# A new order of stages, on all five engines, in the last phase of a four-layer graph kernel

### What is the reference?

```python
x = x + _L0_gnn_ref(_layernorm(x), adj, ...)
x = x + _L0_ffn_ref(_layernorm(x), ...)          # experts
x = x + _L1_gnn_ref(_layernorm(x), adj, ...)     # "second graph layer"
x = x + _L1_ffn_ref(_layernorm(x), ...)          # "slicing layer", the last one

# _L1_ffn_ref (H, P, G, NS, K = 8, 64, 64, 64, 3)
fx = (x @ W_fx.T + b_fx)...; xm = (x @ W_x.T + b_x)...
sw = softmax((xm @ W_slice.T + b_slice) / temp)                  # membership of nodes in slices
st = einsum('bhnc,bhng->bhgc', fx, sw) / (sw.sum(2) + 1e-05)[..., None]
ot = _hydra(st, ...)
out = einsum('bhgc,bhng->bhnc', ot, sw)...
return out @ out_w.T + out_b

# _hydra, on the 64 slices of each graph
zxbcdt = u @ in_w.T                              # z (512), xBC (640), dt (16)
dt = softplus(dt + dt_bias)
xBC = silu(conv_3_taps(xBC) + conv_b)
dA = exp(dt * -exp(A_log))
y = scan forward and backward over the slices (dA, dt, B, C, x) + x * (x @ fcD_w.T + Dp)
yg = y * silu(z); yg = yg * rsqrt(mean(yg ** 2) + 1e-05) * norm_w
return yg @ out_w.T
```

### What does the change do?

Each engine's list of stages in the last phase is replaced by another. The stages, their code and their instructions are the same, and so are the lists of the first phase and of the sync engine.

```diff
--- before.py
+++ after.py
@@ -1002,25 +1002,25 @@
 
 
 LAST_ORDER = {
-    "tensor": """Fa-0 Fa-1 Fa-2 Fb-0 C3' C4' Fc-0 Fb-1 Fa-3 Ft-0 C6' Fc-1 Ft-1 C8' Fb-2 Ft-2 Fc-2 Fb-3 C12' Fc-3 Fa-0' DT Fa-1'
-        X-0 Ft-3 Fa-2' Fb-0' X-1 Fb-1' X-2 Ft-0' Fc-0' X-3 X-4 Ft-1' Fa-3' DA Fb-2' Sm-0 Sx-0 Fc-1' Sx-1 Ft-2' Sm-1 Sx-2
-        Sx-3 Sm-2 Fb-3' Z-0 Ft-3' Fc-2' Z-1 Sa-0 Fc-3' Z-2 Sm-3 Sa-1 Sb-0 X-0' Z-3 Sb-1 Sc-0 Sa-2 DT' X-1' Sc-1 Sd-0
-        X-2' Se-0 Sb-2 X-3' Sa-3 Sc-2 X-4' Sd-1 DA' Sg-0 Sd-2 Se-1 Sx-0' Sm-0' Sb-3 Sx-1' Sx-2' Sa-0' Sm-1' Sc-3 Z-0'
-        Sd-3 Se-2 Sg-1 Se-3 Sg-2 Sa-1' Sx-3' Sg-3 Sm-2' Sb-0' Z-1' Sa-2' Sb-1' Sc-0' Z-2' Sc-1' Sd-0' Sm-3' Sa-3' Sb-2'
-        Se-0' Sd-1' Sg-0' Sc-2' Z-3' Sb-3' Se-1' Sd-2' Sc-3' Sg-1' Se-2' Sd-3' Sg-2' Se-3' Sg-3'""",
-    "scalar": """Fa-0 Fe-0 Fe-1 Fa-1 C3' Fa-2 Fc-0 Fe-2 C6' Fa-3 Ft-0 C7' Fe-3 Ft-1 Fc-1 C8' Ft-2 Fc-2 C12' Fc-3 Fa-0' Fe-0' DT
-        Fe-1' Fa-1' X-0 Ft-3 Xs-0 Fa-2' X-1 De X-2 Ft-0' Fe-2' Fc-0' Xs-1 Xs-2 X-3 X-4 Ft-1' Xs-3 DA Xs-4 Fa-3' Fe-3'
-        Sx-0 Sx-1 Ft-2' Sx-2 Sx-3 Fc-1' Ft-3' Fc-2' Z-0 Z-1 Fc-3' Z-2 X-0' Z-3 Sq-0 Sc-0 DT' Xs-0' Sc-1 Sq-1 X-1' Sd-0
-        X-2' Se-0 Xs-1' Sc-2 Xs-2' X-3' De' X-4' Sd-1 Xs-3' DA' Xs-4' Sq-2 Sx-0' Sx-1' Se-1 Sx-2' Sq-3 Sd-2 Sc-3 Sd-3
-        Se-2 Se-3 Z-0' Sx-3' Sq-0' Z-1' Sc-0' Sc-1' Sd-0' Z-2' Sq-1' Se-0' Sc-2' Sd-1' Z-3' Sq-2' Se-1' Sq-3' Sc-3'
+    "tensor": """Fa-0 Fa-1 Fa-2 Fb-0 C3' C4' Fb-1 Fc-0 C6' Ft-0 Ft-1 Fa-3 Fb-2 C8' Fc-1 Ft-2 Fb-3 Fc-2 Fc-3 Ft-3 C12' DT Fa-0'
+        X-0 X-1 X-2 Fa-1' Fa-2' Fb-0' X-3 Fc-0' Fb-1' X-4 Ft-0' Fa-3' Ft-1' DA Sx-0 Sx-1 Sx-2 Sm-0 Fb-2' Sm-1 Fc-1'
+        Ft-2' Z-0 Fb-3' Fc-2' Sm-2 Sx-3 Ft-3' Fc-3' Sm-3 Sa-0 Z-1 Z-2 Sa-1 Sb-0 Z-3 DT' Sa-2 Sc-0 Sb-1 X-0' X-1' Sa-3
+        Sb-2 Sc-1 Sd-0 X-2' X-3' Se-0 Sd-1 Sc-2 X-4' Sg-0 Se-1 DA' Sb-3 Sd-2 Sm-0' Sx-0' Sc-3 Sg-1 Sm-1' Sx-1' Sa-0'
+        Se-2 Sd-3 Sx-2' Sg-2 Se-3 Sx-3' Sa-1' Sg-3 Z-0' Sb-0' Sa-2' Z-1' Sc-0' Sm-2' Sb-1' Z-2' Z-3' Sm-3' Sa-3' Sc-1'
+        Sd-0' Sb-2' Se-0' Sd-1' Sg-0' Sc-2' Sb-3' Se-1' Sd-2' Sc-3' Sg-1' Se-2' Sd-3' Sg-2' Se-3' Sg-3'""",
+    "scalar": """Fa-0 Fe-0 Fa-1 Fe-1 C3' Fa-2 C6' Fc-0 Fe-2 Ft-0 Ft-1 C7' Fe-3 Fa-3 C8' Fc-1 Ft-2 Fc-2 Fc-3 C12' DT X-0 Fa-0'
+        Fe-0' Xs-0 X-1 X-2 Fa-1' Fe-1' Ft-3 De Fa-2' Fe-2' Xs-1 Fc-0' X-3 Xs-2 X-4 Ft-0' Xs-3 Xs-4 DA Sx-0 Ft-1' Sx-1
+        Fa-3' Fe-3' Sx-2 Ft-2' Fc-1' Fc-2' Sx-3 Ft-3' Fc-3' Z-0 Z-1 Sq-0 Z-2 Sc-0 Z-3 DT' X-0' X-1' Sc-1 Xs-0' Xs-1'
+        X-2' Sd-0 Sq-1 X-3' Xs-2' Se-0 De' Sc-2 Sd-1 X-4' Xs-3' Xs-4' DA' Sq-2 Sq-3 Se-1 Sx-0' Sc-3 Sd-2 Se-2 Sx-1' Sd-3
+        Se-3 Sx-2' Z-0' Sx-3' Sc-0' Z-1' Sq-0' Sq-1' Z-2' Sc-1' Z-3' Sd-0' Se-0' Sq-2' Sd-1' Sc-2' Sq-3' Se-1' Sc-3'
         Sd-2' Se-2' Sd-3' Se-3'""",
-    "gpsimd": """C1' Fe-0 Fe-1 Fe-2 Fe-3 C10' Fe-0' Fe-1' Pd-0 Fe-2' Fe-3' Sb-0 Pd-1 Sb-1 Pd-2 Pd-3 Sq-0 Sb-2 Sb-3 Sq-1 Sq-2 Sq-3
-        Sb-0' Pd-0' Pd-1' Pd-2' Sb-1' Pd-3' Sb-2' Sq-0' Sb-3' Sq-1' Sq-2' Sq-3'""",
-    "vector": """C0' C1' Fa-0 Wz-0 C2' C4' Fa-1 Fe-0 Wz-1 Fe-1 Fb-0 Fa-2 C5' Fc-0 Fb-1 Fa-3 C7' Fe-2 Fe-3 Fb-2 C9' Fc-1 C10' C11'
-        Fc-2 Fb-3 C12' Fc-3 Fa-0' DT Fa-1' D1 Fe-0' Fe-1' X-0 Fb-0' D2 Fb-1' X-1 Fa-2' X-2 Fe-2' Fc-0' D3 X-3 X-4 Fa-3'
-        Fb-2' Sm-0 Fe-3' Sm-1 Sm-2 Fc-1' Fb-3' Fc-2' Sa-0 Fc-3' Sm-3 Sa-1 Sy-0 Sy-1 X-0' DT' Sc-0 Sa-2 Sc-1 D1' X-1'
-        X-2' Sy-2 D2' Sc-2 X-3' D3' X-4' Sg-0 Sa-3 Sm-0' Sy-3 Sm-1' Sc-3 Sa-0' Sg-1 Sg-2 Sg-3 Sa-1' Sy-0' Sm-2' Sy-1'
-        Sc-0' Sa-2' Sc-1' Sm-3' Sa-3' Sy-2' Sg-0' Sc-2' Sy-3' Sc-3' Sg-1' Sg-2' Sg-3'""",
+    "gpsimd": """C1' Fe-0 Fe-1 Fe-2 Fe-3 C10' Pd-0 Fe-0' Pd-1 Fe-1' Fe-2' Fe-3' Pd-2 Sb-0 Sb-1 Sb-2 Sq-0 Sb-3 Pd-3 Sq-1 Sq-2 Sq-3
+        Pd-0' Pd-1' Sb-0' Sb-1' Pd-2' Sq-0' Sq-1' Pd-3' Sb-2' Sq-2' Sb-3' Sq-3'""",
+    "vector": """C0' C4' Fa-0 Wz-0 Fa-1 C1' Fe-0 Wz-1 C2' Fe-1 Fb-0 C5' Fb-1 Fa-2 C7' Fc-0 Fe-2 Fa-3 Fb-2 Fe-3 C9' Fc-1 C10' Fb-3
+        Fc-2 C11' Fc-3 C12' DT Fa-0' D1 X-0 Fe-0' D2 Fa-1' X-1 Fe-1' Fa-2' Fb-0' X-2 D3 Fb-1' Fc-0' X-3 X-4 Fe-2' Fa-3'
+        Sm-0 Fb-2' Fe-3' Fc-1' Sm-1 Fb-3' Sm-2 Fc-2' Sa-0 Fc-3' Sm-3 Sy-0 Sa-1 DT' Sa-2 Sy-1 Sc-0 X-0' D1' Sc-1 X-1' D2'
+        Sy-2 X-2' X-3' Sa-3 Sc-2 D3' Sg-0 X-4' Sy-3 Sm-0' Sg-1 Sc-3 Sa-0' Sg-2 Sg-3 Sm-1' Sa-1' Sy-0' Sm-2' Sa-2' Sc-0'
+        Sy-1' Sm-3' Sc-1' Sa-3' Sy-2' Sg-0' Sc-2' Sy-3' Sc-3' Sg-1' Sg-2' Sg-3'""",
     "sync": """Cs DA Cs' DA' Sg-0 Sg-1 Sg-2 Sg-3 Sg-0' Sg-1' Sg-2' Sg-3'""",
 }
```

### What does the profiler show before the change?

One profiled execution on the slowest core, in us unless ns is written; L12 is line 12 of the kernel. 1 busy time (PEld: TensorE's weight loads), 2 busy tenths in 40 slices (PEclk: granted clock), 3 DMA queues, 4 the chain that ended last, 5 costly groups with the idle time before them and its releaser, 6 DMA issues.

```text
span 322.4 us, 7410 instructions; the slowest of 8 cores (318.8 to 322.4 us)
## 1 busy us (share of the span) xinstructions
PE 285.7 (89%) x2857; PEld 188.7 (59%) x2894; DVE 244.1 (76%) x624; ACT 204.0 (63%) x366; POOL 100.6 (31%) x113
## 2 busy tenths in 40 slices
PE   7778799889989999896576599989999999999996
PEld 3444385866766658674255365485555466666564
DVE  5385887889999684897998789984979984699520
ACT  1400999999999999995357385894246564322331
POOL 5340722427604004314213123132071214533210
PEclk9976999999999999999999999999999999999999
DMA  4993162030141000000000000000000000000000
GB/s 106 207 243 87 59 212 66 11 124 2 35 127 57 2 3 2 1 2 0 2 0 3 0 2 19 0 8 2 1 2 18 0 5 14 16 11 2 8 12 16
DMA packets 8618, 12.00 MB, mean 37 GB/s; under 512 B 3771, under 2 KB 5317, under 8 KB 8582
## 3 DMA queue, kind: packets, MB, share of 16 engines
q1 hardware_dynamic: 8582, 11.51, 13.1%
HBM read 10.62 MB, written 0.52 MB: 35 GB/s over the span
## 4 chain that ended last, share of the span: by engine, by line
PE 31%; DVE 12%; issue 5%; POOL 2%; ACT 1%; SPq 1%; DMA 1%; ACTq 0%; POOLq 0%; DVEq 0%
PE bank L1062 6%; PE bank L1063 6%; PE bank L1061 5%; PE bank L1242 2%; PE bank L1285 2%; PE bank L1299 2%; POOL swbd L1425 1%; PE bank L1222 1%; PE bank L1259 1%; PE bank L1191 1%; DVE cv L1555 1%; DVE U L1492 1%; DVE rowmax_d L1458 1%; SPq L1648 1%; PE bank L1126 1%
## 5 line engine op out<-in xcount | busy, mean ns | idle before, releaser
L743 DVE TENSOR_TENSOR g_lo<-bank,g_hi 128x512 bf16<-128x512 f32 x72 | 46.5, 682 | 9.4 <-ACT bank L643 9.0
L642 ACT ACTIVATE g_hi<-bank,b 128x512 bf16<-128x512 f32 x72 | 51.2, 711 | 1.7 <-PE bank L526 1.2
L539 PE MATMUL bank<-w_hi,g_hi 128*128 128x128 bf16 x288 | 49.1, 219 | 0.7 <-DVE g_lo L743 0.5
L643 ACT ACTIVATE bank<-bank,b 128x512 f32<-128x512 f32 x72 | 49.6, 689 | 0.0
L541 PE MATMUL bank<-w_hi,g_lo 128*128 128x128 bf16 x288 | 49.1, 219 | 0.0
L540 PE MATMUL bank<-w_lo,g_hi 128*128 128x128 bf16 x288 | 49.1, 219 | 0.0
L539 PEld LDWEIGHTS bank<-w_hi,g_hi 128*128 128x128 bf16 x288 | 28.2, 98 | 2.3 <-DVE g_lo L743 0.8
L525 PE MATMUL bank<-h2lo,w_hi 128*128 128x512 bf16 x71 | 26.9, 379 | 2.9 <-DVE g_lo L743 2.2
L540 PEld LDWEIGHTS bank<-w_lo,g_hi 128*128 128x128 bf16 x288 | 28.2, 98 | 1.2
L541 PEld LDWEIGHTS bank<-w_hi,g_lo 128*128 128x128 bf16 x288 | 28.2, 98 | 0.0
L425 POOL TENSOR_TENSOR w_lo<-w_stage,w_hi 128x1024 bf16<-128x1024 f32 x9 | 19.5, 2173 | 25.6 <-DVE w_hi L876 25.4
(11 more groups left out here) (295 smaller groups left out, 702.8 us busy)
## 6 DMA issues: line engine op xcount, KB each, us to landing
w_stage<-in_experts SPq DMA_DIRECT2D x9, 512.0 KB, 4.3
inw_stage<-in_in_wT SPq DMA_DIRECT2D x4, 584.0 KB, 6.5
wo_stage<-in_hy_outT SPq DMA_DIRECT2D x4, 256.0 KB, 5.2
X<-in_x SPq DMA_DIRECT2D x2, 256.0 KB, 5.2
out_x<-X SPq DMA_DIRECT2D x8, 64.0 KB, 1.6
adj_a<-in_adj SPq DMA_DIRECT2D x1, 256.0 KB, 4.0
W_x<-in_W_x SPq DMA_DIRECT2D x1, 256.0 KB
adj_c<-in_adj SPq DMA_DIRECT2D x1, 256.0 KB, 7.5
```

Of the source, the lines that this page charges most:

```text
L539: pe.matmul(out, m.g_hi[e % 3][:, k, tok(t)], m.w_hi[:, e, d], start=(k == 0), stop=False)
L642: act.activation(m.g_hi[e % 3][:, k, :], psH[k][:], ACT.Gelu, bias=bias)
L643: act.activation(psH[k][:], psH[k][:], ACT.Gelu, bias=bias).then_inc(c.gelu, 1)
L743: dve.tensor_tensor(m.g_lo[e % 3][:, k, :], psH[k][:], m.g_hi[e % 3][:, k, :], ALU.subtract).then_inc(p.lo, 1)
```

### How long did it take before?

| | us |
|---|---|
| time, median of 3 runs | 326.64 (323.52 to 326.77) |
| the profiled execution | 324.1 |
| its span on the slowest core | 322.4 |
| TensorE busy | 285.7 (89%) |
| VectorE busy | 244.1 (76%) |
| ScalarE busy | 204.0 (63%) |
| GpSimd busy | 100.6 (31%) |

### What was expected?

VectorE's program order was taken to bound about 151 to 185 us, full TensorE the rest. 2.6 us off the path, about 0.4 us more behind, net 2.2 us passed to the end: 324.2 us expected, between 319.8 and 328.2.

### Did it help?

Run time went up by 0.67%.

| | before | changed |
|---|---|---|
| time, median of 20 runs each, us | 325.33 | 327.06 |
| ratio to before, 95% interval | | 1.0067 (1.004 to 1.0093) |
| span of the profiled execution, slowest core, us | 322.4 | 324.1 |
| TensorE / VectorE busy, us | 285.7 / 244.1 | 291.8 / 242.7 |

The kernel became about 2.2 us slower (0.0067 of 325.33). Ratios and averages over executions leave out those few in which the cores of one die ran visibly longer at a lower clock.

The account below looks back on a forecast made before the run.

Parts of the forecast that it names:

- the gate at DT: At the fourth UT_lo, ahead of the small projection: 1.12 + 0.68 + 0.77 = 2.6 us off the path.
- VectorE's wait of 1.12 us for rstd_c: Before VectorE's normalisation: covered by U of tile 3 and UT_lo of tile 2, 1.12 us off the path.
- h3lo subtraction: On VectorE, ahead of the fourth UT_lo: put behind it, 0.68 us off the path.
- TensorE is full from DT on, so the gain passes to the end.: From the 64-column projection at 185 us on: TensorE full, so the net 2.2 us passes to the end.
- this term: Behind the gate on TensorE: tile 4's projection added, tile 3's membership transposes moved ahead, about 0.4 us more behind.
- The other side that was named: Behind the gate: VectorE nearly full, three chunks back to back, TensorE waits some 6 us: 330 us; slower by over 1%: 0.17.

### Why was the prediction wrong?

The prediction said: VectorE's results reach the gate at DT (the small projection that needs all four transposed tiles) 2.6 us earlier; TensorE is full from there on; so 2.2 us of that reach the end. The first statement held, the second was wrong, and the costs of the new order were missed or set too low. Below, times are counted from the start of the phase that changed, "the head" is each engine's list up to DT, and "the tail" is what follows.

**The gate came earlier as forecast.** On cores whose clock never fell DT started 31.66 us after the phase's start instead of 34.21, 2.55 us earlier for 2.6 forecast. The order covers VectorE's wait of 1.12 us for rstd_c and puts its h3lo subtraction (0.68 us) behind the fourth UT_lo (the lo part of the last transposed tile).

**The step that failed: "TensorE is full from DT on, so the gain passes to the end."** It was read from busy shares of 9.5 to 9.8 us in 10. But DA (the transpose of the step sizes), 25 us further on, where TensorE has done the same set of stages in both orders, came at 58.80 us instead of 58.91: of 2.55 us, 0.11 were left. Windows from the phase's start to DT and from DT to DA, before:

```profile
148.04:182.25 34.21, 21.61 (x243) 14.27 (x243) 29.45 (x85) 16.36 (x33) 8.43 (x12) 1.00 0.00 1
182.25:206.95 24.70, 24.14 (x220) 13.64 (x219) 22.26 (x60) 18.32 (x28) 6.67 (x5) 1.00 0.03 7
```

and changed:

```profile
147.62:179.28 31.66, 20.62 (x244) 14.99 (x244) 28.78 (x82) 15.72 (x33) 8.25 (x12) 1.00 0.00 1
179.28:206.42 27.14, 24.86 (x216) 13.34 (x217) 23.75 (x61) 18.23 (x28) 6.54 (x6) 1.00 0.03 6
```

The first figure behind the comma is TensorE, the third VectorE. Before, TensorE was indeed full from DT to DA, 24.14 of 24.70 us, without a wait over 0.25 us. In the changed kernel the stretch took 2.44 us longer. 0.72 us of that is TensorE work that now stands behind DT (the projection of tile 4, less the transposes that went ahead); the prediction put this term at 0.4 us. 1.72 us is idle time, in a wait of 1.80 us for em_d and one of 0.42 us for swT. A stretch that is full when it starts late needn't be full when it starts early: its inputs have to come earlier too.

**One input came later.** The prediction counted the h3lo subtraction, pushed behind the fourth UT_lo, as 0.68 us gained. But h3lo is what the projection of tile 4 (Fa-0') needs. VectorE turns the scores of that projection into em_d, and only then is their PSUM bank free for the projection of tile 5. The trace of the kernel with the new order up to DT and the old one behind it shows this path best, since behind DT it differs from the kernel before only in the few stages that changed sides. VectorE before (core 2, the phase starts at 148.04 us), then with the new order up to DT (core 3, start 147.20, with TensorE's wait):

```profile
179.39 0.68 DVE L328 TENSOR_TENSOR h3lo<-bank,h3hi 127x512 bf16<-127x512 f32 x1
182.16 0.69 DVE L1463 TENSOR_TENSOR em_d<-bank,rowmax_d 128x512 f32<-128x512 f32 x1
184.30 0.69 DVE L1458 TENSOR_REDUCE rowmax_d<-bank 128x8 f32<-128x512 f32 x1
```

```profile
179.43 0.69 DVE L328 TENSOR_TENSOR h3lo<-bank,h3hi 127x512 bf16<-127x512 f32 x1 [0.62 <-ACT h3hi L277]
181.77 0.69 DVE L1465 TENSOR_TENSOR em_d<-bank,rowmax_d 128x512 f32<-128x512 f32 x1
182.61 0.38 PE L1063 MATMUL bank<-weff_hi,h3hi 128*128 128x512 bf16 x1 [0.95 <-DVE em_d L1465]
183.45 0.69 DVE L1460 TENSOR_REDUCE rowmax_d<-bank 128x8 f32<-128x512 f32 x1 [0.99 <-PE bank L1065]
```

Counted from the phase's start, h3lo moved from 31.35 to 32.23 us and em_d from 34.12 to 34.57. TensorE waited 0.95 us for it, began the projection of tile 5 at 35.41 us as before (35.42), and VectorE took up its scores at 36.25 us instead of 36.26. From there to DA every VectorE instruction of the two kernels starts at the same time within 0.02 us. The gain was gone 4.6 us behind DT. That the two paths met so closely is chance. No run put h3lo or the projection of tile 4 back ahead alone, so it is read from the trace, and not shown by an experiment, that this path took the gain.

**What holds the stretch behind that.** With the new head, the old tail and six of seven polynomial steps of the softplus stage D2 left out, 1.56 us less VectorE work, DA came 0.91 us and the end 1.25 us earlier than without that cut, though TensorE's work was unchanged. D2 stands some 45 us after the start, where both kernels are already level, so this isn't where the gain went. It shows that VectorE (busy 52 of the 59 us up to DA, TensorE 46) also slows TensorE there, in small waits that a share of 9.5 in 10 doesn't show.

**Main cause of the slowdown: the new order behind DT.** Behind the old order up to DT it made the kernel 329.02 us long (ratio 1.0116) and cost 3.15 us on a core at full clock (phase 174.71 us against 171.56), 1.93 of them ahead of DA and 1.22 behind. The converse, the new order up to DT with the old one behind it, was level with the kernel before (325.28 us, ratio 1.0009; phase 171.50). In the changed kernel the earlier DT makes good what the new tail costs ahead of DA (58.80 us against 60.84 with the old order up to DT), and the cost behind DA is left.

**Ahead of DA, waits moved from engine to engine.** The new tail sends three convolution chunks in a row, with D2 ahead of the next softmax on VectorE and Pd-0, which needs D2, ahead of the memberships on GpSimd. TensorE waited 1.80 us for em_d. Taking this wait away by an earlier projection brought one of 3.59 us for GpSimd and a lower clock behind it (DA at 61.25 us). Moving GpSimd's stage as well brought one of 2.57 us for ScalarE (58.55 us). Moving that one brought 0.99 and 1.32 us for VectorE (59.02 us), and 0.71 us for h3lo, which the move itself had put off. In the changed kernel 1.56 us less VectorE work gave only 0.29 us. Several limits lie close together here, and no single one was shown to be the cause.

**Behind DA the new order costs 1.2 us on every core.** From DA to the end a core at full clock took 113.88 us against 112.65 before. It took 113.87 with the new tail behind the old head, and 112.60 with the old tail behind the new head. So it belongs to the new tail, whatever stands ahead. Since the gain at DT had been used up at DA, this stood alone: phase 172.68 against 171.56. Which stages in it cost the time wasn't found. It isn't one wait: besides one of 0.69 us at the last tile, which both kernels have, the changed kernel shows none over 0.31 us behind DA on TensorE. The windows from DA to the end, before and changed, show TensorE busy 1.06 us longer with the same matmuls, so the loss is spread over many short stretches:

```profile
206.95:319.61 112.66, 108.55 (x1096) 67.47 (x1096) 75.87 (x152) 49.46 (x87) 34.09 (x39) 1.00 0.03 8
```

```profile
206.42:320.28 113.86, 109.61 (x1097) 67.54 (x1096) 74.84 (x153) 50.24 (x88) 31.86 (x38) 1.00 0.03 8
```

**A smaller part: the lowered clock now lands on the path.** Over the eight cores of the profiled executions the phase took 171.8 us on average before and 173.8 changed, 2.1 us more, which is about the measured 2.2. The cores at full clock account for 1.1 us. The rest is three cores at 175.4 to 176.3 us, which reached DT only 34.3 to 35.1 us after the start. Windows of TensorE alone (`--engine PE`: busy, clock, DMA share, GB/s), first core 1 before, whose DT came at 34.26 us all the same, then core 4 of the changed kernel, whose DT came at 35.07:

```profile
175.00:180.00 5.00, 4.78 (x44) 0.50 0.01 2
```

```profile
165.00:170.00 5.00, 4.62 (x36) 0.66 0.02 3
...
175.00:180.00 5.00, 2.57 (x27) 0.60 0.00 0
```

At half the clock (1.2 instead of 2.4 GHz) the six cores before that were below full clock ahead of DT lost 0 to 0.6 us at DT, because TensorE waited for VectorE anyway. In the new order VectorE waits for TensorE there. VectorE's and TensorE's timeline on a low-clock core (core 3), then VectorE's on one at full clock (core 2):

```profile
169.74 0.69 DVE L1458 TENSOR_REDUCE rowmax_d<-bank 128x8 f32<-128x512 f32 x1 [1.94 <-PE bank L1063]
...
166.62 1.81 PE L1126 MATMUL bank<-ident,swbd 128*128 128x128 f32 x8 [1.88 <-ACT swT L1330]
```

```profile
167.34 0.69 DVE L1458 TENSOR_REDUCE rowmax_d<-bank 128x8 f32<-128x512 f32 x1 [0.55 <-PE bank L1063]
```

The clock was low right after a wait of 1.88 us of TensorE, but the cores at full clock had the same wait, so what makes it fall on one core and not on another stays open. In each of eight profiled executions with the new head, at least three cores reached DT over 1 us late. The old order isn't immune: one core of the kernel with the old head and the new tail reached it at 36.80 instead of 34.20 us. Over the executions compared, a core whose mean clock was 0.01 lower took 2.8 us longer in the changed kernel (19 executions) and 1.4 us before (35).

How large this part is follows from the kernel with the new order up to DT and the old one behind it, whose cores at full clock are level with those before. The mean span of all eight cores was 320.5 us in 14 executions before and 321.1 us in 11 of that kernel, side by side on one chip, and 322.5 us in 19 of the changed one, measured at another time. So about 0.6 us goes with the clock and about 1.5 us with the new tail. No run held the clock fixed, so this split is an estimate.

**The other side that was named** was nearly right in kind: VectorE at 9.59 of 10 us, three chunks back to back, TensorE waiting. It was priced at 6 us, where the new tail cost 1.9 us ahead of DA and 1.2 us behind it. The lowered clock wasn't in the prediction at all, though the trace before holds it as cores with a mean clock of 0.968 to 0.989. The forecast of 324.2 us also started from 326.64 us, the median of three executions, which lay 1.3 us above that of 20 (325.33); and 326.64 less 2.2 is 324.4 us, not 324.2.

### What carries over to other kernels?

A stretch in which TensorE is busy 9.5 of 10 us isn't proof that an earlier start passes to its end. Ask of every input of that stretch whether it comes earlier too, above all of what was pushed behind the first gate to open it, and compare two traces at common points where the same work is done. When every engine has a fixed list, a wait removed by moving one stage tends to come back at the next engine, so a new list has to be judged by such points in all engines together. A stretch in which other engines wait for TensorE is open to its lowered clock, and on eight cores the slowest one counts.

### What did the runs show of the hardware?

VectorE's addition of two SBUF tensors took 0.68 us before and 1.42 us in the changed kernel, both on a core at full clock. In the changed order GpSimd's membership product runs at that time (VectorE first, then GpSimd):

```profile
171.95 1.42 DVE L316 TENSOR_TENSOR X<-z_c,X 128x512 f32<-128x512 f32 x1
```

```profile
171.27 1.54 POOL L1425 TENSOR_TENSOR swbd<-em_d,rden_d 64x512 f32<-64x512 f32 x1 [3.58 <-DVE rden_d L1472]
```

GpSimd ended at 172.81 us, VectorE 0.56 us later, as if the addition had stood still until GpSimd was done. It is 0.74 of the 0.83 us by which VectorE's busy time up to DA grew. GpSimd's own product took 1.54 us here, where VectorE's half of it had begun 0.04 us before, and 1.04 us in the kernel with an earlier projection, where VectorE stood idle for all but 0.07 us of it. The Trainium skill, page "SBUF — State Buffer", section "SBUF: two separate sides", says that a VectorE operation with two SBUF inputs and a GpSimd operation that reads SBUF share one pair of ports, and that whichever starts first holds it for its whole instruction; this trace agrees with its 1.42 against 0.68 us.

A single wait of 3.59 us of TensorE, in the kernel with an earlier projection, was followed by a lower clock on all four cores that had been at 1.00 up to DT (mean of 0.94 from DT to DA). A wait of 2.57 us at the same place, once GpSimd's stage had moved too, left the three such cores at 1.00.

At the lowered clock the 512-column matmuls of core 3 of the changed kernel started 0.43 us apart, and 0.22 us apart on core 2 at full clock:

```profile
169.07 0.63 PE L1063 MATMUL bank<-weff_hi,h3lo 128*128 128x512 bf16 x1
169.50 0.63 PE L1061 MATMUL bank<-wfx_hi,h3hi 128*128 128x512 bf16 x1
```

```profile
166.71 0.38 PE L1062 MATMUL bank<-weff_lo,h3hi 128*128 128x512 bf16 x1
166.93 0.38 PE L1063 MATMUL bank<-weff_hi,h3lo 128*128 128x512 bf16 x1
```

The Trainium skill, page "TensorE: Matmul & The Clock Gate", section "Wait — 56ns, not 53.3ns?", gives 426.7 and 215.7 ns from start to start for 512 columns at the two levels; the trace agrees.
